# Attention: three banks in rotation for the maxima groups, three for the scores

### What does this kernel compute?

```python
q = q * cos + rotate_half(q) * sin
k = k * cos + rotate_half(k) * sin
scores = jnp.einsum('bqhd,bkhd->bhqk', q, k) * scale + bias[None]
attn = jax.nn.softmax(scores, axis=-1)
out = jnp.einsum('bhqk,bkhd->bqhd', attn, v)
```

### What was edited?

Before, the maxima groups used two banks for m = 0 to 3 and from m=4 four (the banks of `a_ps_t` had been turned and copied out by then), and the scores always used two. Now bank 0 of `a_ps_t` goes to the maxima groups from m=1, and bank 1 to the scores from u=4: each kind has three banks in rotation. The waits follow.

```diff
-LAST_IN_TURN_BANKS = 6
         def max_bank(m):
-            pair, half = m // 2, m % 2
-            if pair >= 2 and pair % 2 == 0:
-                return a_ps_t[:, half, :].rearrange("p (a t) -> p a t", t=T)
-            return a_ps_m[:, half]
-
-        def group_in_same_max_bank(m):
-            return m - 4 if m >= 6 else m - 2
+            if m % 3 == 1:
+                return a_ps_t[:, 0, :].rearrange("p (a t) -> p a t", t=T)
+            return a_ps_m[:, 0 if m % 3 == 2 else 1]
+
+        def score_bank(b, u):
+            if u < 4 or not b.shifted(1):
+                return a_ps_s[:, u % 2]
+            if u % 3 == 1:
+                return a_ps_t[:, 1, :].rearrange("p (a t) -> p a t", t=T)
+            return a_ps_s[:, 0 if u % 3 == 2 else 1]
+
+        def last_in_score_bank(b, u):
+            if not b.shifted(1):
+                return u - 2
+            return {2: 0, 3: 1, 5: 2, 6: 3}.get(u, u - 3)
+        M_LAST_IN_T, U_LAST_IN_T = MU - 3, SU - 3
...
                 if g >= 2:
                     pe.wait_ge(a_t, b.count(TG, g - 1))
-                elif b.shifted(-1):
-                    pe.wait_ge(a_v_max, b.shifted(-1).count(MU, 2 * LAST_IN_TURN_BANKS + g + 1))
+                elif b.shifted(-1) and g == 0:
+                    pe.wait_ge(a_v_max, b.shifted(-1).count(MU, M_LAST_IN_T + 1))
+                elif b.shifted(-2):
+                    pe.wait_ge(a_exp, b.shifted(-2).count(SU, U_LAST_IN_T + 1))
...
                 pe.wait_ge(a_t, b.count(TG, 2 * quad + 2))
-                if m == 0 and b.shifted(-1):
+                if m >= 3:
+                    pe.wait_ge(a_v_max, b.count(MU, m - 2))
+                elif m == 1:
+                    pe.wait_ge(a_t, b.count(TG, TG - 1))
+                elif m == 2 and b.shifted(-1):
                     pe.wait_ge(a_mt, b.shifted(-1).count(1, 1))
-                if m in (4, 5):
-                    pe.wait_ge(a_t, b.count(TG, TG + m - 5))
-                elif m >= 2:
-                    pe.wait_ge(a_v_max, b.count(MU, group_in_same_max_bank(m) + 1))
                 elif b.shifted(-1):
-                    pe.wait_ge(a_v_max, b.shifted(-1).count(MU, MU + m - 1))
+                    pe.wait_ge(a_v_max, b.shifted(-1).count(MU, MU))
...
-                if u >= 2:
-                    pe.wait_ge(a_exp, b.count(SU, u - 1))
-                elif b.shifted(-1):
+                if u == 4 and b.shifted(1):
+                    pe.wait_ge(a_t, b.shifted(1).count(TG, TG))
+                elif u >= 2:
+                    pe.wait_ge(a_exp, b.count(SU, last_in_score_bank(b, u) + 1))
+                elif u < 2 and b.shifted(-1):
                     pe.wait_ge(a_exp, b.shifted(-1).count(SU, SU + u - 1))
                 for n in range(2):
                     pair = 2 * quad + n
-                    ins = nc.tensor.matmul(a_ps_s[:, half, n, :], a_stack_t[b.par][rows, 1, pair, kc * P:(kc + 1) * P],
+                    ins = nc.tensor.matmul(score_bank(b, u)[:, n, :], a_stack_t[b.par][rows, 1, pair, kc * P:(kc + 1) * P],
                                            a_stack_t[b.par][rows, 0, pair, :], start=True, stop=True)
...
-                nc.scalar.activation(a_probs[:, u % 8], a_ps_s[:, u % 2], ACT.Exp).then_inc(a_exp, 1)
+                nc.scalar.activation(a_probs[:, u % 8], score_bank(b, u), ACT.Exp).then_inc(a_exp, 1)
```

### What does the profiler show before the change?

The page is one execution under the profiler, slowest core; times in us unless marked ns, Lnnn a source line. Parts: engine busy times, 40 slices in busy tenths (PEclk is TensorE's granted clock), DMA queues, the critical chain, the costliest instruction groups (busy, mean ns, idle before and its releaser), DMA issues.

```text
span 828.3 us, 16569 instructions
## 1 busy us (share of the span) xinstructions
PE 706.1 (85%) x5090; PEld 516.6 (62%) x5090; DVE 689.9 (83%) x1230; ACT 485.8 (59%) x955; POOL 430.8 (52%) x331
## 2 busy tenths in 40 slices
PE   2365999999999998689999999999999867767775
PEld 1254888888888876566666666666665424444443
DVE  6856888888888788878999999899998558888885
ACT  3333445555445342338887788887887755555653
POOL 3523656555665655744445555544454426555553
PEclk9676999999999999889999999999999797898899
DMA  8710000000000000010000000000001000000011
GB/s 275 239 34 0 1 1 1 0 0 0 0 0 1 1 1 1 1 51 3 3 2 2 1 1 2 1 1 1 1 1 52 2 1 13 26 26 25 27 39 51
DMA packets 17719, 18.35 MB, mean 22 GB/s; under 512 B 1670, under 2 KB 16912, under 8 KB 17680
## 3 DMA queue, kind: packets, MB, share of 16 engines
q1 hardware_dynamic: 17084, 17.66, 6.6%
q10 hardware_dynamic: 596, 0.20, 0.1%
HBM read 13.39 MB, written 4.19 MB: 21 GB/s over the span
## 4 chain that ended last, share of the span: by engine, by line
PE 58%; DVE 18%; issue 9%; ACT 8%; POOL 4%; DMA 1%; POOLq 0%; DVEq 0%; ACTq 0%; SPq 0%
PE ps_o L540 9%; PE a_ps_pv L635 7%; PE a_ps_t L579 7%; PE a_ps_s L620 6%; PE a_ps_m L599 5%; DVE f_ps_small L1608 4%; PE ps_gu L504 4%; PE ps_gu L506 4%; PE ps_gu L505 4%; PE a_ps_t L599 3%; DVE f_hcode L1624 2%; DVE maxima L1523 2%; PE a_ps_pv L643 1%; ACT stack_t L934 1%; ACT probs L943 1%
## 5 line engine op out<-in xcount | busy, mean ns | idle before, releaser
L943 ACT ACTIVATE probs<-a_ps_s 128x512 f32<-128x512 f32 x256 | 148.1, 602 | 30.3 <-PE a_ps_s L620 25.7
L1523 DVE TENSOR_REDUCE maxima<-a_ps_m 128x2 f32<-128x512 f32 x160 | 102.6, 682 | 11.1 <-PE a_ps_m L599 11.0
L620 PE MATMUL a_ps_s<-stack_t 64*128 64x256 f32 x512 | 102.6, 315 | 3.1 <-ACT probs L943 1.5
L540 PE MATMUL ps_o<-w2t,hqt 128*128 128x256 f32 (+1 forms) x384 | 99.1, 393 | 1.3 <-ACT hqt L871 0.7
L1166 POOL TENSOR_TENSOR stack<-roped,stack 128x512 f32<-128x512 f32 x32 | 42.8, 1337 | 109.6 <-DVE stack L1513 108.2
L504 PE MATMUL ps_gu<-w1h,yth 128*128 128x352 f32 x256 | 86.8, 339 | 4.6 <-DVE h L1336 4.6
L934 ACT CAST stack_t<-a_ps_t 128x512 fp32r<-128x512 f32 x128 | 71.8, 584 | 31.1 <-PE a_ps_t L579 30.8
L635 PE MATMUL a_ps_pv<-probs,v_aug 128*32 128x256 f32 x1024 | 84.9, 404 | 3.0 <-ACT probs L943 2.9
L579 PE MATMUL a_ps_t<-idf,stack 128*128 128x128 f32 x512 | 76.8, 290 | 8.8 <-POOL stack L1166 5.1
L505 PE MATMUL ps_gu<-w1l,yth 128*128 128x352 f32 x256 | 83.1, 325 | 0.0
L506 PE MATMUL ps_gu<-w1h,ytl 128*128 128x352 f32 x256 | 83.1, 324 | 0.0
(11 more groups left out here) (181 smaller groups left out, 1703.9 us busy)
## 6 DMA issues: line engine op xcount, KB each, us to landing
xres<-in_x SPq DMA_DIRECT2D x16, 256.0 KB, 3.2
ctx<-in_ctx SPq DMA_DIRECT2D x16, 256.0 KB, 3.8
out_x<-f_y SPq DMA_DIRECT2D x16, 256.0 KB, 2.1
w1a_raw<-in_w_gate_up SPq DMA_DIRECT2D x1, 1024.0 KB, 5.8
w_raw<-in_w_fc SPq DMA_DIRECT2D x1, 1024.0 KB, 5.5
w_raw<-in_w_proj SPq DMA_DIRECT2D x1, 1024.0 KB, 4.9
w_raw<-in_w_down SPq DMA_DIRECT2D x1, 704.0 KB, 9.2
stack_t<-neg_max_t SPq DMA_DIRECT2D x32, 8.0 KB
```

The source lines that it names most:

```text
L540: ins = nc.tensor.matmul(ps_o[:, c, :], hqt[0:rows, g, n, :], w2t[0:rows, k, :], start=k == 0, stop=k == KH0 - 1)
L620: ins = nc.tensor.matmul(a_ps_s[:, half, n, :], a_stack_t[b.par][rows, 1, pair, kc * P:(kc + 1) * P], a_stack_t[b.par][rows, 0, pair, :], ...
L943: nc.scalar.activation(a_probs[:, u % 8], a_ps_s[:, u % 2], ACT.Exp).then_inc(a_exp, 1)
L1523: nc.vector.tensor_reduce(a_maxima[:, b.par, c, 4 * quad + half:4 * quad + half + 3:2], max_bank(m), X, ALU.max).then_inc(a_v_max, 1)
```

### How long did it take before?

| | us |
|---|---|
| median of 3 runs (828.79 to 832.0) | 831.66 |
| the profiled execution, its own time | 830.41 |
| its span | 828.3 |
| TensorE busy in the span | 706.1 (85%) |
| VectorE busy | 689.9 (83%) |
| ScalarE busy | 485.8 (59%) |
| GpSimd busy | 430.8 (52%) |
| in the 30 us from 400 to 430: TensorE, VectorE, ScalarE busy | 28.87, 27.06, 23.93 |

### Did it help?

Run time stayed within half a per cent, down by 0.35%.

| | before | after |
|---|---|---|
| median of 22 runs, us | 830.86 | 827.24 |
| ratio after to before, 95% interval | | 0.9965 (0.9953 to 0.9977) |
| span of the profiled execution, us | 828.3 | 827.2 |
| mean granted TensorE clock in it | 0.938 | 0.925 |

A forecast was written before the change was run, and what follows sets the result against it. TensorE was taken as close to full, VectorE and ScalarE behind it only through the banks. -0.3 us a batch over 15 batches, -4 to -5 us, and about -0.5 us from the first batch gave 827.5 us, range 822 to 833.5.

The forecast's parts named there:

- The third score bank: Score weights in the steady attention stage: removes a small wait for exponentials, 2.4 us in 12 batches, 0.2 us each.
- The freed start: Maxima groups m=2 and m=3: m=2 free, m=3 waits only for the first maximum; estimated gain 0.5 us a batch.
- The price of three back in place of four: Maxima groups from m=6 wait for the reduction three back, not four: m=12 stalls about 0.4 us a batch.
- The first batch: Maxima of the first batch: m=3 waits for one reduction less, about -0.5 us.
- the sum of the prediction: Steady attention stage: -0.5 - 0.2 + 0.4 = -0.3 us a batch.
- The likeliest of the three outcomes named: Whole kernel: faster by over 0.5%, chance 0.45; within 0.5% had 0.38, slower by over 0.5% 0.17.
- The strongest way to the other side: Tight maxima groups m=8, 10, 12, 14 stall 0.2 to 0.3 us each batch; 0.4 us net more, about 838 us.

### Why was the prediction right in its total, and where its terms were off?

The main cause, shown by runs: the gain comes from the start of the maxima groups, where m=2 and m=3 no longer wait for reductions (0.593 us a batch), and it is paid for by waits for the reduction three back, not four (0.322 us). The third score bank is what lets the whole gain of the start come through. Together the steady period, the time from one turning of the row maxima to the next, averaged over 13 batches, went from 18.493 to 18.222 us a batch. The steps, each in a kernel of its own:

| kernel | start of maxima | maxima banks later | score banks | us a batch |
|---|---|---|---|---|
| before | waits | 4 | 2 | 18.493 |
| only the later maxima banks changed | waits | 3 | 2 | 18.815 |
| the change, early waits put back | waits | 3 | 3 | 18.815 |
| the change, scores in two banks | free | 3 | 2 | 18.561 |
| the change | free | 3 | 3 | 18.222 |
| another division of the same banks: four for maxima from m=1, two for scores | free | 4 | 2 | 18.225 |

Point by point:

- The freed start, predicted at -0.5 us a batch. The place was right: m=2 to m=4 went from 1.83 to 1.36 us. With the two early waits put back by hand the kernel took 18.815 us a batch, so the start is worth 0.593 in the change, but only 0.254 (18.815 to 18.561) where the scores have two banks. The prediction treated it as a gain of its own; it is bound to the next point.
- The third score bank, predicted at -0.2 us a batch from a small wait of the score weights for exponentials, which in the trace is that of u=9. This step failed. With only that wait put back the period stayed at 18.223. What TensorE gains at u=9 (0.29 us) it loses at once at m=9 and m=10 (0.30 us), which stand behind the reductions of m=6 and m=7. The bank pays at u=5: once m=2 and m=3 no longer wait, TensorE comes to u=5 before ScalarE has done the exponential of u=3. With that one wait put back the period was 18.565, the full 0.34 us. While m=2 and m=3 still waited, this wait was hidden behind theirs and could not be seen in the trace of the kernel before: with both of their waits back the third score bank is worth nothing (18.815 with it and without it).
- The price of three back in place of four, predicted at +0.4 us a batch at m=12. Measured alone, with the early waits kept and two score banks: +0.322, with 0.29 us of idle at m=12; with the start free, 0.336 (18.225 against 18.561). The place was right and the size nearly so. In the change itself m=9 and m=10 wait as well. The prediction had given every group but m=12 a slack of 0.1 to 0.5 us. It had not moved TensorE forward by what it wins before them, and the slack was read too high even in the trace of before: m=10 starts there at 470.30, and the reduction of m=7 ends at 469.11 + 1.28 = 470.39.
- The first batch, predicted at -0.5 us. It gave nothing: the first turning of the maxima is at 364.57 before and 364.62 after. VectorE does start m=4 0.55 us earlier there (352.27, before 352.82). But VectorE does one operation every 0.60 us, and two waits now ask for one reduction more: the last maxima group, m=15, waits for m=12 and no longer for m=11 (it starts at 362.17, before 362.12), and bank 0 of the turned groups is left by m=13 and no longer by m=12, so the first turned group of the next batch starts at 362.86, before 362.81. The step that failed is that the price of three back was put at nothing in this batch, and the moved wait of the turned group at nothing anywhere. This is read from the trace; no run isolated it, and which of the two waits holds more is not known.
- Not forecast: the last batch with maxima took longer in the profile of the change, 641.72 - 620.92 = 20.80 us against 644.56 - 624.42 = 20.14. VectorE has a 2.28 us reduction for the weights between m=7 and m=8 there, and TensorE stands behind it longer with three banks (m=11 waits for m=8) than with four (m=12 waits for m=8). The waits of TensorE in that stretch, 625 to 646 us before (total us, times, longest):

```profile
PE a_ps_t L599 <- DVE maxima L1523: 1.3, 1, 1.3
```

and 622 to 643 us after:

```profile
PE a_ps_m L611 <- DVE maxima L1537: 2.2, 1, 2.2
```

The longer stall is shown; that it makes the batch longer is not. The granted clock stood at 0.50 from about 639 to 643 us before, and from about 635 us to the end of the batch after, in both from the stall on. In the kernel with only the wait of u=5 put back, which has the same three banks and a stall of 2.1 us there, the clock stayed at 1.00 until the end of the batch, and the batch took 644.81 - 625.76 = 19.05 us, less than before the change. The turnings that end this batch, before, with the change, and with the wait of u=5 put back:

```profile
644.56 0.39 PE L606 MATMUL a_ps_m<-idf,maxima 128*16 128x128 f32 x2 [0.22 <-DVE maxima L1523]
...
641.72 0.60 PE L618 MATMUL a_ps_m<-idf,maxima 128*16 128x128 f32 x2
...
644.81 0.39 PE L618 MATMUL a_ps_m<-idf,maxima 128*16 128x128 f32 x2
```

In the total, 13 batches by -0.271 are -3.5 us. The ratio 0.9965 gives -2.9 us of 830.86, with an interval of 1.9 to 3.9 us, so the steady stage alone explains the total within its noise, and what the first and the last batch add cannot be told from it.

That the sum of the prediction came out so near, -0.3 us a batch against -0.271, is in part luck. The 0.2 us of the score bank were not there where they were looked for; the start gave 0.593 and not 0.5, because the score bank helps it at u=5, and the price was 0.322 and not 0.4. These two differences make up for most of the missing term. The absolute figure of 827.5 us is near 827.24 also because it was counted from a median of three runs, 831.66, which the 22 runs put at 830.86: the forecast was a gain of 4.2 us, and 2.9 were measured. The likeliest of the three outcomes named, faster by over 0.5%, did not come; within 0.5% did. The strongest way to the other side, several tight groups that stall at once, did happen, at m=9, 10 and 12, but the first two stalls only take back what the third score bank gives at u=9.

The spans of the two profiles differ by only 1.1 us, and the one after had a lower clock behind the steady stage. Windows, 620 to 650 us, before (columns: length, then busy time of TensorE, its weight loads, VectorE, ScalarE, GpSimd, then the granted clock, the DMA share and GB/s):

```profile
620.00:650.00 30.00, 26.12 (x242) 16.66 (x240) 23.65 (x43) 21.49 (x42) 15.50 (x5) 0.94 0.11 37
```

and after:

```profile
620.00:650.00 30.00, 25.58 (x216) 16.16 (x212) 21.18 (x43) 19.81 (x38) 15.27 (x5) 0.81 0.11 37
```

The granted clock is 0.94 before and 0.81 after in that stretch. Why it differs was not tried.

### What carries over to other kernels?

When a change takes away a wait, run the schedule forward by what it wins before judging the next buffer: the wait that was hidden behind the first one becomes the limit, and a spare buffer that is worth nothing while another wait stands (18.815 us with the third score bank and without it) is worth 0.34 us a round when that wait is gone (18.561 and 18.222). Count depth where the consumer has its long operations too: the same banks, given four to the maxima and two to the scores instead of three and three, have the same steady period (18.225), but 0.5% less total time (823.96 us). In the first batch VectorE gets there sooner, and in the last TensorE's stall behind the long reduction is 1.3 us and not 2.2; how much of the rest is the clock is open. In a stage that repeats, time the period between two marks many rounds apart: here kernels fell into groups that agree within 0.004 us a round (18.222, 18.223 and 18.225), where the total of one kernel scatters by several us.

### What did the runs show of the hardware?

Two maxima or score groups whose rows lie on opposite halves of TensorE (64 rows each) ran at the same time. With the change, TensorE's timeline has m=12 and the score group behind it, u=13, like this:

```profile
470.61 0.38 PE L611 MATMUL a_ps_m<-stack_t 64*128 64x256 f32 x1 [0.29 <-DVE maxima L1537]
470.62 0.38 PE L634 MATMUL a_ps_t<-stack_t 64*128 64x256 f32 x1
470.83 0.28 PE L611 MATMUL a_ps_m<-stack_t 64*128 64x256 f32 x1
470.84 0.28 PE L634 MATMUL a_ps_t<-stack_t 64*128 64x256 f32 x1
```

Each pair starts 0.01 us apart, and it takes 0.44 us from the first of the four matmuls to the start of the product by V at 471.05. In the kernel before, m=3 and u=5 lie on the same half and follow each other; the same four matmuls take 466.19 - 465.53 = 0.66 us to the product by V:

```profile
465.53 0.50 PE L599 MATMUL a_ps_m<-stack_t 64*128 64x256 f32 x2
465.87 0.40 PE L620 MATMUL a_ps_s<-stack_t 64*128 64x256 f32 x2
466.19 0.64 PE L635 MATMUL a_ps_pv<-probs,v_aug 128*32 128x256 f32 x8
```

The Trainium skill, "TensorEngine Tiling (Array Packing)", section "Available Configurations", lists this mode as two tiles of 64 by 128, and its section "Gotcha 1: PSUM Pressure" says that different row tiles write to different banks; the banks of m=12 and u=13 are indeed different ones (`a_ps_m` and `a_ps_t`).

A stall of a maxima group also holds up the score group behind it in TensorE's program. The group u=13 needed the exponential of u=10, which had ended at about 469.39, and yet it started only at 470.62, behind m=12. So the wait on VectorE shows in ScalarE's idle time too:

```profile
471.19 0.60 ACT L957 ACTIVATE probs<-a_ps_t 128x512 f32<-128x512 f32 x1 [0.20 <-PE a_ps_t L634]
```
